# Raw edges as three bf16 parts, adjoining no-edge passes and setup casts on ScalarE in a two-layer graph attention kernel

## The chip, the cores and the metric

The kernel runs on one core of a Trainium2 chip. The metric is device time in microseconds: 1849.69 us is the median of three runs (1846.68 to 1850.27).

## The reference

N = 4096 nodes, 128 features, a sparse weighted adjacency `adj` (about 0.4% edges). Layer 0 is graph attention with 8 heads of 16 features, layer 1 an attention with one score per node; each is followed by a residual and a layer norm.

```
# layer 0
h = (x @ W.T).reshape(n, H, D)
attn = a_src[:, None, :] + a_dst[None, :, :] + adj[:, :, None] * edge_W[:, 0] + edge_b
attn = where(adj > 0, attn, -inf);  attn = where(attn >= 0, attn, 0.2 * attn)
h_out = einsum('ijh,jhd->ihd', softmax(attn, axis=1), h)
y = relu(layernorm(h_out @ fuse_W.T + fuse_b) * ln_g + ln_b)
x = layernorm(x + y)
# layer 1
e = where(adj != 0, exp(adj * (x @ H_v) - rowmax), 0)
out = layernorm(x + (e / sum(e)) @ x)
```

## The kernel before

Layer 0 takes 76% of the time and is where the change is. The target nodes are cut into 4 blocks of 1024 columns (`ib`), the source nodes into 32 tiles of 128 (partitions). The work goes in *pairs* of source tiles, 16 per block and 64 in all. A pair has 16 *slots* `s`: head `h = s // 2` and tile `q = s % 2`. One slot is one 128 x 1024 array of attention weights. Its life, engine by engine:

- TensorE builds the logits in a PSUM buffer `z_ps[q]` (two banks, one buffer per tile of the pair). For head 0 (slots 0 and 1) it puts in 4 x adj through a matmul with a scaled identity `id_4`: the **raw edges**, `raw_edges`, L428. Then for every head it adds that head's row with the **pick matmul**, `next_head`, L434, two bf16 products of 24 rows. The buffer carries the sum on from head to head, a chain that starts again from the raw edges at each pair.
- VectorE makes the **score pass**, L811: the greater of the logits and a per-source bound, minus an array `vals` that is huge where there is no edge. It is the one reader of the PSUM buffer.
- ScalarE takes the **exponential**, L587, in place.
- TensorE **gathers**, `gather`, L448: the weights times the hidden tile `h_tile` into the accumulators, eight steps `n` for heads 0 to 3 (`g = 0`) and eight for heads 4 to 7 (`g = 1`). Two tables say behind which slot's pick matmul a step stands: `LATE` puts the eight steps of the pair before's `g = 1` at slots 1 to 8, `EARLY` the eight of this pair's `g = 0` at slots 9 to 15, with two (6 and 7) at slot 15.

Ahead of a pair, `vals` is prepared for its two tiles: VectorE's **no-edge pass**, L731, gives 2^100 where adj is not above 0; GpSimd subtracts adj from it, L348; ScalarE takes an absolute value, L562, when slots 10 and 12 are done. The no-edge passes of the next pair stand in VectorE's queue just ahead of the score passes of slots 0 and 1. GpSimd also makes the **hidden tile**, `hidden`, L353 and L355, the source features times an exponential, for each tile of a pair; the gather of slot 9 needs the first.

Every engine runs its own queue in the order written; they meet in semaphores. Slot `s` of TensorE waits until score `s - 2` has been made (`score_ready`), since that frees the buffer; score `s` waits for its pick matmul (`z_mm`). SyncE reloads a buffer of `adj_in` when the raw edges and the subtraction of its tile are done.

The setup projects x, splits the q rows into three bf16 parts, sends them through DRAM and back into `q_rows`, and casts the identity and the pick matrix on VectorE (L770, L771) between the first two no-edge passes and the copies of the hidden projection (L778). TensorE's projection L411 has three buffers, and from the fourth group on waits for those copies.

## Time and profile before

| | |
|---|---|
| median of three runs | 1849.69 us |
| profiled execution | 1849.2 us, its span 1847.4 us |
| layer 0's pairs | from about 42 to 1443 us |
| VectorE busy | 1589.2 us, 86% |
| TensorE busy | 1516.2 us, 82% |
| ScalarE busy | 1498.5 us, 81% |
| GpSimd busy | 389.8 us, 21% |

Busy shares are taken over the whole span and over stages with different limits, so they do not say which wait ends last; the timeline of a single pair does. In a timeline a line is a run of like instructions: the start of the first, the time from there to the end of the last, engine, line, operation, what it writes and reads, the count, and in brackets the idle time of the engine before it and what ended it. Ends of matmuls are modelled; their starts are what the argument should rest on. PEld is TensorE's load of the stationary operand, which may run beside a matmul. A float32 matmul stands as two records, a bf16 one as one. Spans on GpSimd are rough.

### The profile page before, as it was taken

The page shows a single profiled execution, that of the slowest core. Times are in us where ns is not written, and L with a number is a line of the kernel's source. Part 1 is how long each engine was busy: PE and PEld are TensorE (multiplying, and loading weights), DVE is VectorE, ACT ScalarE, POOL GpSimd, SP SyncE. Part 2 cuts the span into 40 slices and gives each one's busy share as a digit, 9 for nine tenths or more (in the row PEclk, how much of TensorE's full clock was granted, in tenths as well). Part 3 has the DMA queues.
Part 4 walks back from the last instruction along what each step waited for, and adds up shares of the span by engine and source line. Part 5 has one row for each costly group of instructions (what it writes and reads, how often), then busy time and mean ns, then how long its engine had stood idle before and what let it go on. Part 6 is the DMA issues. An engine that isn't in the chain of part 4 may idle for free.

```text
span 1847.4 us, 37951 instructions
## 1 busy us (share of the span) xinstructions
PE 1516.2 (82%) x13078; PEld 638.7 (35%) x13078; DVE 1589.2 (86%) x1611; ACT 1498.5 (81%) x1541; POOL 389.8 (21%) x407
## 2 busy tenths in 40 slices
PE   4888888888888888888888888888888353999896
PEld 3222222222222222222222222222222132999896
DVE  4899999999999999999999999999999377676666
ACT  2889999999889999999899999998899333767765
POOL 2222222222222222222222222223222001000000
PEclk8899999999999999999999999999999787999998
DMA  4111111111111111111111111111110202787674
GB/s 147 44 57 46 45 45 45 46 46 47 58 55 45 45 45 46 46 46 47 58 55 45 45 46 46 46 45 48 60 52 23 57 0 91 259 270 255 230 259 137
DMA packets 45066, 144.73 MB, mean 78 GB/s; under 512 B 5016, under 2 KB 10008, under 8 KB 44952
## 3 DMA queue, kind: packets, MB, share of 16 engines
q1 hardware_dynamic: 44952, 143.89, 23.5%
q8 instruction: 37, 0.61, 0.1%
q10 hardware_dynamic: 64, 0.13, 0.0%
q14 instruction: 13, 0.11, 0.0%
HBM read 141.31 MB, written 2.69 MB: 78 GB/s over the span
## 4 chain that ended last, share of the span: by engine, by line
PE 39%; DVE 35%; issue 20%; ACT 2%; DVEq 2%; DMA 1%; SPq 0%; ACTq 0%; POOL 0%; POOLq 0%
DVE big L811 29%; PE ps L428 13%; PE ps L537 11%; PE ps L448 8%; PE ps L434 6%; DVEq L809 2%; ACT big L666 1%; DVE stat L963 1%; DVE big L1041 1%; ACT big L687 0%; DVE big L1061 0%; DVE big L973 0%; DVEq L811 0%; PE ps L403 0%; PE ps L411 0%
## 5 line engine op out<-in xcount | busy, mean ns | idle before, releaser
L811 DVE SCALAR_TENSOR_TENSOR big<-ps,low_d,fifth 128x1024 f32<-128x1024 f32 x1024 | 1232.6, 1276 | 89.3 <-PE ps L434 89.3
L587 ACT ACTIVATE big<-big,w_exp 128x1024 f32<-128x1024 f32 x1024 | 1151.7, 1144 | 138.4 <-DVE big L811 114.5
L448 PE MATMUL ps<-big,h_tile 128*32 128x256 f32 x8192 | 644.7, 393 | 2.3 <-ACT big L587 2.3
L434 PE MATMUL ps<-q_rows,pick_sb 24*128 24x512 bf16 x2048 | 399.6, 387 | 198.0 <-DVE big L811 198.0
L348 POOL TENSOR_TENSOR fifth<-fifth,adj_in 128x1024 f32<-128x1024 f32 x130 | 307.9, 2368 | 685.3 <-DVE fifth L731 685.3
L434 PEld LDWEIGHTS ps<-q_rows,pick_sb 24*128 24x128 bf16 x2048 | 96.2, 91 | 721.3 <-DVE big L811 595.1
L428 PE MATMUL ps<-adj_in,id 128*128 128x512 f32 x512 | 254.0, 619 | 0.0
L448 PEld LDWEIGHTS ps<-big,h_tile 128*32 128x32 f32 x8192 | 169.5, 108 | 233.4 <-issue 219.2
L537 PE MATMUL ps<-fifth,big 128*128 (+1 forms) x2048 | 237.6, 280 | 14.3 <-DVE big L1041 14.2
L537 PEld LDWEIGHTS ps<-fifth,big 128*128 128x128 f32 x2048 | 236.2, 196 | 16.4 <-issue 15.3
L1041 DVE SCALAR_TENSOR_TENSOR big<-agg,big 128x1024 f32<-128x1024 f32 x128 | 153.8, 1223 | 81.9 <-ACT big L687 81.4
L687 ACT ACTIVATE big<-agg,stat 128x1024 f32<-128x1024 f32 x128 | 156.2, 1238 | 65.7 <-PE ps L537 65.6
L562 ACT ACTIVATE fifth<-fifth 128x1024 f32<-128x1024 f32 x130 | 135.4, 1042 | 0.0
L353 POOL TENSOR_TENSOR h_tile<-hid,f_all 128x128 f32 x128 | 51.5, 402 | 369.9 <-PE ps L448 369.9
L428 PEld LDWEIGHTS ps<-adj_in,id 128*128 128x128 f32 x512 | 86.8, 189 | 102.1 <-issue 85.6
L666 ACT ACTIVATE big<-big,stat (+1 forms) x96 | 37.2, 388 | 86.7 <-DVE stat L965 86.1
L731 DVE TENSOR_SCALAR fifth<-adj_in 128x1024 f32<-128x1024 f32 x130 | 92.0, 708 | 0.3 <-issue 0.3
L387 POOL PARTITION_ALL_REDUCE out_of_range<-out_of_range x1 | 0.3, 350 | 266.5 <-DVE out_of_range L829 266.5
L520 PE MATMUL ps<-fuse_sb,adj_in 128*128 128x128 f32 x128 | 26.2, 388 | 35.3 <-DVE adj_in L979 35.3
L520 PEld LDWEIGHTS ps<-fuse_sb,adj_in 128*128 128x128 f32 x128 | 24.5, 295 | 42.5 <-DVE adj_in L979 42.5
L514 PE MATMUL ps<-agg,sel_sb 128*128 x32 | 18.2, 700 | 22.0 <-DMA agg<-z_inv_rows 22.0
L381 POOL TENSOR_TENSOR big<-fifth,rows_sb 128x512 f32 x8 | 10.1, 1265 | 88.3 <-DVE fifth L973 54.1
(108 smaller groups left out, 267.9 us busy)
## 6 DMA issues: line engine op xcount, KB each, us to landing
adj_in<-adjT SPq DMA_DIRECT2D x130, 512.0 KB, 3.4
agg<-adjT SPq DMA_DIRECT2D x128, 512.0 KB, 4.5
big<-xT SPq DMA_DIRECT2D x4, 512.0 KB, 5.6
out<-big SPq DMA_DIRECT2D x8, 256.0 KB, 4.9
big<-pick SPq DMA_DIRECT2D x1, 512.0 KB, 7.1
q_rows<-part_dram SPq DMA_DIRECT2D x2, 192.0 KB
rows_sb<-rows SPq DMA_DIRECT2D x1, 256.0 KB, 8.2
part_dram<-big SPq DMA_DIRECT2D x4, 48.0 KB
```

What stands on the lines that cost most here:

```text
L348: nc.gpsimd.tensor_tensor(vals[:, r, 0:IB], vals[:, r, IB:2 * IB], adj_in[:, r, :], ALU.subtract).then_inc(neg_ready, 1)
L428: last = nc.tensor.matmul(z_ps[:, q, b, :], id_4[:, :], adj_in[:, r, b * HALF:(b + 1) * HALF], start=True, stop=True)
L434: last = nc.tensor.matmul(z_ps[:, q, b, :], pick_sb[b * HP:b * HP + QT, h, :], q_rows[b * HP:b * HP + QT, ib * IB + b * HALF:ib * IB + (b ...
L448: last = nc.tensor.matmul(acc[c * HP:(c + 1) * HP, g, b, half * QUART:(half + 1) * QUART], h_tile[:, q, g * HG + c, :], weights[:, q, g * ...
L537: last = nc.tensor.matmul(sums1(s, t), e_all[:, q % ES, t * P:(t + 1) * P], fifth[:, bass.ds(jt * XW, F + 1)], start=False, stop=stop and ...
L562: nc.scalar.activation(vals[:, r, IB:2 * IB], vals[:, r, 0:IB], ACT.Abs, scale=1.0 / ALPHA).then_inc(abs_ready, 1)
L587: nc.scalar.activation(weights[:, q, h, :], weights[:, q, h, :], ACT.Exp, scale=w_exp[:, h:h + 1]).then_inc(weight_ready, 1)
L666: last = nc.scalar.activation(sq_all[:, col], y_all[:, col], ACT.Square, bias=ln_stat(n, 0, c, t), accum_out=ln_stat(n, 1, c, t))
L687: nc.scalar.activation(e_all[:, q % ES, :], ring[:, q, :], ACT.Exp, scale=stat[:, 4, bass.ds(jt, 1)], bias=stat[:, 5, 0:1]).then_inc(e_raw, 1)
L731: nc.vector.tensor_scalar(vals[:, r, IB:2 * IB], adj_in[:, r, :], 0.0, NO_EDGE, ALU.is_le, ALU.mult).then_inc(no_edge_ready, 1)
L811: nc.vector.scalar_tensor_tensor(out=weights[:, q, h, :], in0=z_ps[:, q, :, :].rearrange("p b n -> p (b n)"), scalar=low_d[:, bass.ds((jt ...
L1041: nc.vector.scalar_tensor_tensor(out=e_all[:, q % ES, :], in0=ring[:, q, :], scalar=0.0, in1=e_all[:, q % ES, :], op0=ALU.not_equal, op1=A ...
```

## The change

`id_4` becomes bf16. A new tile `rest` takes, for each tile of the pair, what is left of adj when its upper 16 bits are taken away. `upper` and `lower` are views of a float32 array as bf16 with a step of two elements. GpSimd's new `adj_parts` makes, in two passes, adj minus its upper half, and that minus its own upper half, which is written as bf16 into the lower half; the three parts are then upper(adj), upper(rest) and lower(rest). `raw_edges` runs three bf16 products for each of the two column halves where it ran one float32 product. `EARLY` loses slot 15: slots 13 and 14 take two steps each. VectorE's two no-edge passes stand together ahead of the score pass of slot 0. In the setup, the two casts are on ScalarE, after the third copy of the hidden projection, and the two range reductions of q on VectorE follow the making of `f_all`.

```diff
-EARLY = {9: (0,), 10: (1,), 11: (2,), 12: (3,), 13: (4,), 14: (5,), 15: (6, 7)}
+EARLY = {9: (0,), 10: (1,), 11: (2,), 12: (3,), 13: (4, 5), 14: (6, 7)}
...
-        id_4 = sb("id_4", [P, P])
+        id_4 = sb("id_4", [P, P], BF16)
+        rest = sb("rest", [P, 2, IB])
...
+        def upper(v):
+            return v.bitcast(BF16).rearrange("p (n two) -> p n two", two=2)[:, :, 1]
+        def lower(v):
+            return v.bitcast(BF16).rearrange("p (n two) -> p n two", two=2)[:, :, 0]
...
+            def adj_parts(k, r, q):
+                pool.wait_ge(adj_mm, AHEAD - 1 + k)
+                nc.gpsimd.tensor_tensor(rest[:, q, :], adj_in[:, r, :], upper(adj_in[:, r, :]), ALU.subtract).then_inc(rest_ready, 1)
+                pool.wait_ge(rest_ready, k + 1)
+                nc.gpsimd.tensor_tensor(lower(rest[:, q, :]), rest[:, q, :], upper(rest[:, q, :]), ALU.subtract).then_inc(parts_ready, 1)
...
             no_edge_minus(0, 0)
             no_edge_minus(1, 1)
+            adj_parts(0, 0, 0)
+            adj_parts(1, 1, 1)
...
                 for q in range(2):
                     no_edge_minus(kp * 2 + 2 + q, (r + 2 + q) % AHEAD)
+                adj_parts(kp * 2 + 2, (r + 2) % AHEAD, 0)
                 for q in range(2):
                     hidden(kp * 2 + q, jj * 2 + q, q)
+                adj_parts(kp * 2 + 3, (r + 3) % AHEAD, 1)
...
-            def raw_edges(m, q, r):
+            pe.wait_ge(id_ready, 2)
+            def raw_edges(kp, m, q, r):
                 pe.wait_ge(adj_arrived[r], m * 16 + 16)
-                for b in range(NH):
-                    last = nc.tensor.matmul(z_ps[:, q, b, :], id_4[:, :], adj_in[:, r, b * HALF:(b + 1) * HALF], start=True, stop=True)
+                pe.wait_ge(parts_ready, kp * 2 + q + 1)
+                for n, part in enumerate((upper(adj_in[:, r, :]), upper(rest[:, q, :]), lower(rest[:, q, :]))):
+                    for b in range(NH):
+                        last = nc.tensor.matmul(z_ps[:, q, b, :], id_4[:, :], part[:, b * HALF:(b + 1) * HALF], start=n == 0, stop=n == 2,
+                                                skip_group_check=True)
                 last.then_inc(adj_mm, 1)
...
+                if i == 2:
+                    act.wait_ge(later_in, LATER * 16)
+                    nc.scalar.activation(id_4[:, :], ident_sb[:, :], ACT.Identity, scale=4.0).then_inc(id_ready, 1)
+                    nc.scalar.copy(pick_sb[:, :, :], pick_in[0:QB]).then_inc(id_ready, 1)
...
-            dve.wait_ge(later_in, LATER * 16)
-            tick(nc.vector.tensor_scalar(id_4[:, :], ident_sb[:, :], 4.0, None, ALU.mult))
-            tick(nc.vector.tensor_copy(pick_sb[:, :, :], pick_in[0:QB]))
-            tick(nc.vector.tensor_reduce(q_range[:, 0:1], q_all, AX.X, ALU.max))
-            tick(nc.vector.tensor_reduce(q_range[:, 1:2], q_all, AX.X, ALU.min))
...
+            tick(nc.vector.tensor_reduce(q_range[:, 0:1], q_all, AX.X, ALU.max))
+            link(nc.vector.tensor_reduce(q_range[:, 1:2], q_all, AX.X, ALU.min))
...
+                    if s == 0:
+                        for n in range(2):
+                            dve.wait_ge(score_ready, SC0 + kp * SLOTS + n - 1)
+                            no_edges(m + (r + 2) // AHEAD, (r + 2 + n) % AHEAD)
                     if h == 0:
-                        dve.wait_ge(score_ready, SC0 + kp * SLOTS + q - 1)
-                        no_edges(m + (r + 2) // AHEAD, (r + 2 + q) % AHEAD)
                         dve.wait_ge(abs_ready, k + 1)
...
+            dve.wait_ge(parts_ready, STEPS + 2)
```

What stands in the queues now is shown at three places. Line numbers of the changed kernel are higher: its raw edges are L454, its pick matmul L461, its gather L475.

TensorE, the end of a pair and the start of the next, before (slots 13 to 15, then 0 and 1; `ps` is PSUM, `id` the scaled identity):

```order
L434 MATMUL ps<-q_rows,pick_sb 128x512 x2
L448 MATMUL ps<-big,h_tile 32x256 x4
L458 REGISTER_ALU
L434 MATMUL ps<-q_rows,pick_sb 128x512 x2
L448 MATMUL ps<-big,h_tile 32x256 x4
L458 REGISTER_ALU
L434 MATMUL ps<-q_rows,pick_sb 128x512 x2
L448 MATMUL ps<-big,h_tile 32x256 x8
L458 ISA
L428 MATMUL ps<-adj_in,id 128x512 x2
L434 MATMUL ps<-q_rows,pick_sb 128x512 x2
```

TensorE, the same place of the changed kernel:

```order
L461 MATMUL ps<-q_rows,pick_sb 128x512 x2
L475 MATMUL ps<-big,h_tile 32x256 x8
L485 REGISTER_ALU
L461 MATMUL ps<-q_rows,pick_sb 128x512 x2
L475 MATMUL ps<-big,h_tile 32x256 x8
L485 REGISTER_ALU
L461 MATMUL ps<-q_rows,pick_sb 128x512 x2
L485 ISA
L451 ISA
L454 MATMUL ps<-adj_in,id 128x512 x2
L454 MATMUL ps<-rest,id 128x512 x4
L461 MATMUL ps<-q_rows,pick_sb 128x512 x2
```

The eight gather matmuls that stood between slot 15's pick matmul and the raw edges are split over slots 13 and 14, and the raw edges are six matmuls where there were two.

VectorE, the start of a pair, before (`fifth` holds `vals`, `big` the weights):

```order
L731 TENSOR_SCALAR fifth<-adj_in 128x1024 [waits adj_arrived_2]
L806 ISA
L811 ISA [waits z_mm,agg_mm_0,abs_ready]
L811 REGISTER_ALU
L811 SCALAR_TENSOR_TENSOR big<-ps,low_d,fifth 128x1024
L804 REGISTER_ALU
L731 TENSOR_SCALAR fifth<-adj_in 128x1024 [waits adj_arrived_3,score_ready]
```

VectorE, the start of a pair in the changed kernel, where the no-edge pass is L762 and the score pass L841:

```order
L762 TENSOR_SCALAR fifth<-adj_in 128x1024 [waits adj_arrived_2]
L833 REGISTER_ALU
L762 TENSOR_SCALAR fifth<-adj_in 128x1024 [waits adj_arrived_3,score_ready]
L836 ISA
L841 ISA [waits z_mm,agg_mm_0,abs_ready]
L841 REGISTER_ALU
L841 SCALAR_TENSOR_TENSOR big<-ps,low_d,fifth 128x1024
```

The second no-edge pass has moved from behind the first score pass of the pair to in front of it.

GpSimd, one pair, before:

```order
L348 TENSOR_TENSOR fifth<-fifth,adj_in 128x1024 [waits no_edge_ready]
L347 REGISTER_ALU
L348 TENSOR_TENSOR fifth<-fifth,adj_in 128x1024 [waits no_edge_ready]
L352 REGISTER_ALU
L353 ISA [waits agg_mm_1]
L353 REGISTER_ALU
L353 TENSOR_TENSOR h_tile<-hid,f_all 128x8x16
L355 COPY h_tile<-f_all 128x8
```

GpSimd, the same in the changed kernel (the subtraction is L360, the hidden tile L372 and L374; the second hidden tile and the second tile's parts follow):

```order
L360 TENSOR_TENSOR fifth<-fifth,adj_in 128x1024 [waits no_edge_ready]
L359 REGISTER_ALU
L360 TENSOR_TENSOR fifth<-fifth,adj_in 128x1024 [waits no_edge_ready]
L364 REGISTER_ALU
L365 TENSOR_TENSOR rest<-adj_in 128x1024 [waits adj_mm]
L367 TENSOR_TENSOR rest<-rest 128x1024 [waits rest_ready]
L371 REGISTER_ALU
L372 ISA [waits agg_mm_1]
L372 REGISTER_ALU
L372 TENSOR_TENSOR h_tile<-hid,f_all 128x8x16
L374 COPY h_tile<-f_all 128x8
```

Two new passes stand between the subtractions and the first hidden tile, and two more, not shown, behind the second.

## Rows read from the trace of the kernel before

**Rows 1.** Page, costliest groups: line, engine, op, count | busy, mean | idle, releaser
```profile
L811 DVE SCALAR_TENSOR_TENSOR big<-ps,low_d,fifth 128x1024 f32<-128x1024 f32 x1024 | 1232.6, 1276 | 89.3 <-PE ps L434 89.3
...
L434 PE MATMUL ps<-q_rows,pick_sb 24*128 24x512 bf16 x2048 | 399.6, 387 | 198.0 <-DVE big L811 198.0
L348 POOL TENSOR_TENSOR fifth<-fifth,adj_in 128x1024 f32<-128x1024 f32 x130 | 307.9, 2368 | 685.3 <-DVE fifth L731 685.3
...
L428 PE MATMUL ps<-adj_in,id 128*128 128x512 f32 x512 | 254.0, 619 | 0.0
```

**Rows 2.** Timeline of VectorE, one pair: start, length (us), count [idle <-releaser]
```profile
599.40 13.19 DVE L811 SCALAR_TENSOR_TENSOR big<-ps,low_d,fifth 128x1024 f32<-128x1024 f32 x11
612.51 0.68 DVE L731 TENSOR_SCALAR fifth<-adj_in 128x1024 f32<-128x1024 f32 x1
614.26 1.28 DVE L811 SCALAR_TENSOR_TENSOR big<-ps,low_d,fifth 128x1024 f32<-128x1024 f32 x1 [1.06 <-PE ps L434]
615.46 0.72 DVE L731 TENSOR_SCALAR fifth<-adj_in 128x1024 f32<-128x1024 f32 x1
616.49 14.39 DVE L811 SCALAR_TENSOR_TENSOR big<-ps,low_d,fifth 128x1024 f32<-128x1024 f32 x12 [0.30 <-PE ps L434]
```

**Rows 3.** Timeline of TensorE (PEld: weight loads), end of the same pair
```profile
610.27 0.39 PE L434 MATMUL ps<-q_rows,pick_sb 24*128 24x512 bf16 x2 [0.23 <-DVE big L811]
...
610.59 1.07 PE L448 MATMUL ps<-big,h_tile 128*32 128x256 f32 x16
...
611.59 1.98 PE L428 MATMUL ps<-adj_in,id 128*128 128x512 f32 x4
...
612.12 0.19 PEld L428 LDWEIGHTS ps<-adj_in,id 128*128 128x128 f32 x1 [0.24 <-issue]
...
612.55 0.19 PEld L428 LDWEIGHTS ps<-adj_in,id 128*128 128x128 f32 x1 [0.24 <-issue]
...
613.50 0.39 PE L434 MATMUL ps<-q_rows,pick_sb 24*128 24x512 bf16 x2
...
613.82 1.98 PE L428 MATMUL ps<-adj_in,id 128*128 128x512 f32 x4
...
615.74 0.39 PE L434 MATMUL ps<-q_rows,pick_sb 24*128 24x512 bf16 x2
...
633.45 1.98 PE L428 MATMUL ps<-adj_in,id 128*128 128x512 f32 x4
```

**Rows 4.** Timeline of ScalarE, end of the same pair
```profile
610.75 1.04 ACT L562 ACTIVATE fifth<-fifth 128x1024 f32<-128x1024 f32 x1
611.70 3.21 ACT L587 ACTIVATE big<-big,w_exp 128x1024 f32<-128x1024 f32 x3
```

**Rows 5.** Timeline of GpSimd, the hidden tile
```profile
620.29 0.40 POOL L353 TENSOR_TENSOR h_tile<-hid,f_all 128x128 f32 x1 [1.66 <-PE ps L448]
620.64 0.20 POOL L355 COPY h_tile<-f_all 128x8 f32 x1
```

**Rows 6.** Timeline of the setup, all engines
```profile
20.79 1.29 DVE L731 TENSOR_SCALAR fifth<-adj_in 128x1024 f32<-128x1024 f32 x2
...
21.56 5.02 POOL L348 TENSOR_TENSOR fifth<-fifth,adj_in 128x1024 f32<-128x1024 f32 x2 [19.65 <-DVE fifth L731]
21.99 2.36 DVE L770 TENSOR_SCALAR id<-ident_sb 128x128 f32<-128x128 f32 x1
24.27 2.85 DVE L771 CAST pick_sb<-big 56x1024 bf16<-56x1024 f32 x1
...
29.53 7.28 PE L411 MATMUL ps<-proj,big 128*128 128x136 f32 x40 [13.27 <-DVE d_all L778]
...
40.51 0.42 DVE L796 TENSOR_TENSOR f_all<-f_all,w_f 128x256 f32<-128x256 f32 x1
...
44.85 12.12 DVE L811 SCALAR_TENSOR_TENSOR big<-ps,low_d,fifth 128x1024 f32<-128x1024 f32 x10
```

**Rows 7.** Page, DMA issues: count, KB each, us to landing
```profile
adj_in<-adjT SPq DMA_DIRECT2D x130, 512.0 KB, 3.4
```

More of the change, by code:

```diff
@@ L189, in gnn_kernel @@
         abs_ready = sem("abs_ready")
+        rest_ready = sem("rest_ready")
+        parts_ready = sem("parts_ready")
+        id_ready = sem("id_ready")
         adj_mm = sem("adj_mm")
@@ L459, in pair @@
                     if h == 0:
-                        raw_edges(m, q, r + q)
+                        raw_edges(kp, m, q, r + q)
                     next_head(ib, q, h)
```

## The prediction, made before the changed kernel was run

> **What bounds the kernel now.** I read the costliest groups first, to see which engine is full and what it idles for. The score pass on VectorE (L811) takes 1232.6 us of the span in 1024 instructions, and nearly all idle time before it, 89.3 us, was ended by the pick matmul L434 [rows 1]. So VectorE is the bound, apart from a hole that TensorE makes. VectorE's own timeline shows where: once per pair of source tiles. Eleven score passes run in 13.19 us, the last 1.28 long, so one starts every (13.19 - 1.28) / 10 = 1.191 us and nothing waits; then come a no-edge pass of 0.68, an idle 1.06, one score pass, a no-edge pass of 0.72, an idle 0.30, and the next run [rows 2]. 64 x (1.06 + 0.30) = 87 us: these two holes are the 89.3.
>
> Third, TensorE around the holes [rows 3]. The raw edges of slot 0 start at 611.59 and hand over to the pick matmul at 613.50: 1.91 us. 0.32 later, at 613.82, the raw edges of slot 1 start; their pick matmul is at 615.74 (1.92), and the score pass of slot 1 follows at 616.49 [rows 2], 0.75 after. From raw edges to raw edges of the next pair it is 633.45 - 611.59 = 21.86 us, and this loop closes exactly: 1.91 + 0.32 + 1.92 + 0.75 = 4.90 from raw edges to score 1; 14 x 1.191 = 16.68 from score 1 to score 15; 0.28 from score 15 to the next raw edges; sum 21.86. VectorE alone would need 16 x 1.191 + 2 x 0.65 = 20.35. The loop through TensorE is what sets the pair.
>
> Of the 0.28, half is TensorE's own: score 15 of this pair starts at 611.31 (599.40 + 10 x 1.191), and an ordinary pick matmul starts 0.15 after a score pass (610.27 against score 14 at 610.12); the raw edges come at 611.59 because slot 15 had two steps of gather, 610.59 to 611.59 [rows 3].
>
> **The change part by part.**
>
> *Six bf16 products for two fp32.* The fp32 pair is four records. Their weight loads stand 0.43 apart (612.12, 612.55), so the pair is 4 x 0.43 = 1.72 plus 0.19 for filling and handing over [rows 3]. An fp32 record is two passes over 512 columns, so a pass is 0.215; the group means say the same (619 ns against 387 for a 512-column bf16 matmul, 0.23 less) [rows 1]. Six bf16 matmuls are 6 x 0.215 + 0.19 = 1.48 us, 0.43 less, twice per pair. No row shows a moving operand read with a step of two elements. The bounds are 0.215 and 0.43 a matmul: the upper one is an fp32 record's time, since a strided bf16 row spans as many bytes as an fp32 row. I take 0.215, since the nearest row in kind is the bf16 matmul (387). At 0.43 the raw edges would take 6 x 0.43 + 0.19 = 2.77.
>
> *The gather steps of slot 15 move to 13 and 14.* A slot with two steps takes 610.27 to 611.59 = 1.32, against 1.191 that VectorE gives, so slots 13 and 14 push slot 15 back by 2 x 0.13 = 0.26. A pick matmul needs 0.75 to its score pass and starts 0.15 after the score pass before: 1.191 - 0.90 = 0.29 in hand. It just fits. In return the raw edges start 0.15, not 0.28, after score 15: 0.13 gained. If the 0.29 is not there, up to 0.1 is lost instead.
>
> *Both no-edge passes adjoin.* Same two instructions, now ahead of score 0. Two in a row took 1.29 [rows 6]. Queued behind the second are score 0 and all that follows, but score 0 has to wait for its pick matmul anyway: raw edges 0.15 after score 15, score 0 possible 1.48 + 0.75 later, at 2.38; VectorE is free at 1.20 + 1.29 = 2.49 after score 15. So score 0 is not held, the second pass now lies where VectorE idled, and no pass stands between score 0 and score 1 any more. Its wait on score 15 is met by then, and so is the one for its tile: SyncE reloads a buffer when the raw edges of the pair before release it, some 18 us ahead, and a reload lands in 3.4 [rows 7].
>
> New loop: 1.48 + 0.32 + 1.48 + 0.75 = 4.03; 16.68; 0.15. Sum 20.86, against 21.86: **1.00 us per pair**. VectorE's 20.35 is still below it, so an idle of about 0.5 stays before score 1.
>
> *Four GpSimd passes per pair.* The two subtractions of today start 0.77 after a no-edge pass starts and take 5.02 for two when both passes come together [rows 6]; ended 5.79 after the first no-edge pass. Then the parts of one tile, two passes that I price like today's subtraction at 2.37 [rows 1], with 0.1 for the wait between them: 10.6. Behind them on the queue is the hidden tile (0.35 to its copy, 0.20 for that, 0.55 in all) [rows 5]: 11.2. Waiting for that is the first gather step of slot 9. The first no-edge pass starts 1.20 after score 15 and score 1 starts 0.15 + 4.03 = 4.18 after it, so score 1 is at 2.98 on this clock and score 8 at 2.98 + 7 x 1.191 = 11.32; the pick matmul 0.15 later, the gather step 0.32 after that: 11.79. In hand 0.6, then 0.30 that a one-step slot leaves over, and 0.29 before VectorE notices: 1.2 in all, or 0.6 for each of the two passes. So up to 2.97 a pass the new work costs nothing. The bounds: no gain if the pass is faster, as it is off the loop; upward the nearest row is the 128-element product, 0.40 [rows 5], which scaled by eight is 3.2 and would cost 2 x 0.23 = 0.46 a pair. The second tile's parts end by about 17 of 20.86 and are wanted by TensorE in the next pair, with the pick matmuls and the gather queued behind that wait; VectorE's new wait for the last parts, behind its last score, is met for the same reason.
>
> *ScalarE* has room: three exponentials in a run take 3.21, at most 1.07 each, and an absolute value holds it 0.95 (610.75 to 611.70) [rows 4], so a pair needs 16 x 1.07 + 2 x 0.95 = 19.0 of 20.86.
>
> *Setup.* VectorE's cast of the identity took 2.36 us for 128 elements and that of pick 2.85, beside two GpSimd passes; a no-edge pass of 1024 elements takes 0.65 [rows 6]. They were not computing, they were waiting beside GpSimd. The Trainium skill, page "SBUF — State Buffer", section "SBUF: two separate sides", states that some forms of VectorE and any GpSimd pass share one port pair as an exclusive lock, the later of the two blocked for the whole instruction. The trace agrees with that rule: 2.36 us for 128 elements. On ScalarE the casts fall into its wait for the next hidden projection. VectorE thereby reaches its hidden copies, which let TensorE go on at 29.53, behind its no-edge passes (end 22.08) instead of behind 29.3: 7.2 us earlier. Coming back: the two range reductions (2.4 together, between 27.12, where the cast of pick ends, and 29.5) now stand behind f; four passes on GpSimd, 4 x 2.37 + 0.2 after 26.58, keep the second tile's parts back to 36.3, and with 1.48 + 0.75 score 1 back to 38.5; VectorE's way is 40.93 (the end of f) - 7.2 + 2.4 + 1.29 + 1.19 = 38.6, plus up to one GpSimd pass of 2.37 where it meets one: 41.0. I take 40.3, nearer to the upper, as several of VectorE's passes there can meet GpSimd: against 44.85 [rows 6], 4.5 gained. Bounds: 38.6 (6.3 gained), and 1.7 lost if another wait of the setup (the q rows' way through DRAM) was due only then, and the raw edges take 2.77 twice in place of 1.91.
>
> Sum: 63 boundaries x 1.00 = 63.0, setup 4.5, nothing behind the loop. The profiled execution took 1849.2 us (span 1847.4, 1.8 around it), the median of the runs 1849.7. 1849.2 - 67.5 = **1782 us**.
>
> **Rivals.**
>
> *TensorE leaves the loop.* If the raw edges take 1.22 or less, VectorE's 20.35 rules: 1.51 x 63 + 4.5 = 99.6 saved, 1750. For it: the 0.19 for filling holds part of an fp32 weight load, itself 0.19 [rows 3], and a bf16 one should be shorter. Against: six passes alone are 1.29.
>
> *GpSimd a little late*: passes of 3.0 to 3.4 us. At 3.2 it gives back 29 of the 63: about 1811.
>
> *GpSimd becomes the bound; slower than before.* Place: hidden tile before slot 9, and the next no-edge pass. Two subtractions, four passes and two hidden tiles are 7.1 + 4T per pair. From T = 3.45 this passes 20.86, and the lateness of the hidden tile, 2 x (T - 2.97), eats the 1.00 at about the same T. At T = 4.0 the pair is 23.1, 1.24 more than now: 1849 + 78 - 4 = 1923. For it: bf16 parts at a step and mixed types, no such row today. Against: the passes move the same 1024 elements and the 2.37 hardly varies. Once GpSimd still runs when the no-edge passes come, they stretch too, as the cast of the identity did [rows 6]. The Trainium skill's lock ("SBUF — State Buffer", section "SBUF: two separate sides") would make that up to one whole GpSimd pass a pair.
>
> *The strided read costs double; slower.* Raw edges 2.77: 6.61 + 16.68 + 0.15 = 23.44, 1.58 more per pair: 1849 + 100 - 4 = 1945. It turns slower from 0.30 per matmul on. For it: nothing here reads TensorE's moving side at a step. The Trainium skill, page "SBUF — State Buffer", section "Door 1: The DMA port swizzle", says that two or more accesses to a 16-byte line keep full bandwidth; bf16 at a step of two makes four, so by that rule it would be 0.215 and this rival falls. No row here shows it.
>
> *The change doesn't do what it says*: slots 13 and 14 or the extra wait take back what the products save, about 1845.
>
> **How the numbers follow.** Forecast 0.62 (its own range 1770 to 1800: setup bounds and 0.1 a pair either way); TensorE off the loop 0.12; GpSimd a little late 0.08; GpSimd the bound 0.08; double strided read 0.08; no effect 0.02. Within 0.2% (3.7 us, about what a measurement of this kernel can tell from no change): 0.03, from the last and the edge of the little-late case. Faster 0.62 + 0.12 + 0.07 = 0.81; slower 0.16. For 8 in 10 the range runs from below the VectorE bound, 1746, to 1835, past the little-late case; it leaves out the two slower ones.
>
> **What would show it.** Right: six bf16 records ending 1.48 after they start; no idle before score 0 and about 0.5 before score 1; pairs of 20.9 us; GpSimd passes near 2.4 and GpSimd busy near 1000 us; score 1 of the first pair at about 40. Wrong: idle before a score pass in the middle of a pair (the hidden tile), no-edge passes of a microsecond or more (GpSimd), or raw-edge records 0.43 apart.

## The result, and the profile after

The changed kernel takes 1783.87 us (median of four runs, 1783.29 to 1788.0) against 1849.82 of the kernel before: a ratio of 0.9652 with a 95% interval of 0.9634 to 0.9670, 66 us less. The forecast was 1782. Its profiled execution is the longest of the four, 1788.0 us with a span of 1786.2, and is compared with the span of 1847.4 before. Where executions of one kernel lie more than 1.5% apart, as those of run 3 below do, the fast ones are compared.

Page of the changed kernel, costliest groups (the columns of [rows 1]):

```profile
L841 DVE SCALAR_TENSOR_TENSOR big<-ps,low_d,fifth 128x1024 f32<-128x1024 f32 x1024 | 1232.5, 1276 | 33.5 <-PE ps L461 32.1
...
L461 PE MATMUL ps<-q_rows,pick_sb 24*128 24x512 bf16 x2048 | 399.3, 387 | 169.4 <-DVE big L841 169.4
L360 POOL TENSOR_TENSOR fifth<-fifth,adj_in 128x1024 f32<-128x1024 f32 x130 | 331.0, 2566 | 388.7 <-DVE fifth L762 388.7
```

VectorE still idles almost only for TensorE's pick matmul (32.1 of the 33.5 us), but 33.5 in place of 89.3 [rows 1]: one hole a pair is left of two. Timeline of VectorE over two pairs; it answers to [rows 2]:

```profile
605.80 1.28 DVE L762 TENSOR_SCALAR fifth<-adj_in 128x1024 f32<-128x1024 f32 x2
607.04 1.28 DVE L841 SCALAR_TENSOR_TENSOR big<-ps,low_d,fifth 128x1024 f32<-128x1024 f32 x1
608.82 17.97 DVE L841 SCALAR_TENSOR_TENSOR big<-ps,low_d,fifth 128x1024 f32<-128x1024 f32 x15 [0.50 <-PE ps L461]
626.70 1.29 DVE L762 TENSOR_SCALAR fifth<-adj_in 128x1024 f32<-128x1024 f32 x2
...
629.82 17.97 DVE L841 SCALAR_TENSOR_TENSOR big<-ps,low_d,fifth 128x1024 f32<-128x1024 f32 x15 [0.49 <-PE ps L461]
```

Score 0 follows the two no-edge passes without a wait, score 1 waits 0.50, and the other 14 run through. From score 1 to score 1 it is 629.82 - 608.82 = 21.00, the next one 20.90. TensorE at the same place (answers to [rows 3]):

```profile
604.83 0.62 PE L454 MATMUL ps<-adj_in,id 128*128 128x512 bf16 x2 [0.63 <-DVE big L841]
605.29 1.06 PE L454 MATMUL ps<-rest,id 128*128 128x512 bf16 x4
606.29 0.39 PE L461 MATMUL ps<-q_rows,pick_sb 24*128 24x512 bf16 x2
606.61 0.62 PE L454 MATMUL ps<-adj_in,id 128*128 128x512 bf16 x2
...
608.07 0.39 PE L461 MATMUL ps<-q_rows,pick_sb 24*128 24x512 bf16 x2
...
617.63 0.64 PE L475 MATMUL ps<-big,h_tile 128*32 128x256 f32 x8
...
625.84 0.62 PE L454 MATMUL ps<-adj_in,id 128*128 128x512 bf16 x2 [0.73 <-DVE big L841]
...
667.56 0.62 PE L454 MATMUL ps<-adj_in,id 128*128 128x512 bf16 x2 [0.54 <-DVE big L841]
```

Raw edges 606.29 - 604.83 = 1.46, pick 0.32, raw edges 1.46, 0.75 to score 1. GpSimd (answers to [rows 5]):

```profile
611.61 1.89 POOL L365 TENSOR_TENSOR rest<-adj_in 128x1024 f32<-128x1024 f32 x1
613.58 1.90 POOL L367 TENSOR_TENSOR rest<-rest 128x1024 bf16<-128x1024 f32 x1
615.43 0.40 POOL L372 TENSOR_TENSOR h_tile<-hid,f_all 128x128 f32 x1
615.78 0.20 POOL L374 COPY h_tile<-f_all 128x8 f32 x1
```

A parts pass is 1.9, and the hidden tile is there at 615.98, 1.65 ahead of its gather at 617.63. Where the time went is read from the first no-edge pass of the second pair and the first pass behind the last score. Before:

```profile
64.64 0.68 DVE L731 TENSOR_SCALAR fifth<-adj_in 128x1024 f32<-128x1024 f32 x1
...
1443.21 0.41 DVE L837 TENSOR_REDUCE q_range<-f_all 128x1 f32<-128x256 f32 x1
```

After:

```profile
61.80 1.29 DVE L762 TENSOR_SCALAR fifth<-adj_in 128x1024 f32<-128x1024 f32 x2
...
1379.70 0.41 DVE L868 TENSOR_REDUCE q_range<-f_all 128x1 f32<-128x256 f32 x1
```

63 pairs: 1378.57 / 63 = 21.88 before and 1317.90 / 63 = 20.92 after, 0.96 a pair, 60.7 us. Up to the first stamp 2.8 are gained. Behind the last, 404.2 before and 406.5 after: 2.3 lost. 60.7 + 2.8 - 2.3 = 61.2, the difference of the spans. That stretch behind the pairs lay between 397.9 and 405.6 in the traces of the kernels below, none of which touches it; it varies by more than the 2.3, which therefore can't be put down to the change. The four runs of the changed kernel differ in the same way: the other three took 1783.29 to 1783.95, so the 66 us of the medians and the 61.2 of the traces are not in conflict.

### The profile page after: what moved, and what is told of

Read it like the earlier page. It is cut to its first block, busy times and chain, and to the rows that moved or that the text cites. A ratio compares the mean times of both kernels' runs of the same rounds, so it can differ in the third digit from the quotient of the medians.

```text
span 1786.2 us, 38950 instructions
## 1 busy us (share of the span) xinstructions
PE 1449.4 (81%) x13334; PEld 624.9 (35%) x13334; DVE 1580.5 (88%) x1609; ACT 1499.9 (84%) x1543; POOL 897.1 (50%) x667
## 4 chain that ended last, share of the span: by engine, by line
DVE 38%; PE 33%; issue 22%; DVEq 2%; ACT 2%; DMA 1%; SPq 0%; ACTq 0%; POOL 0%; POOLq 0%
DVE big L841 33%; PE ps L564 11%; PE ps L454 11%; PE ps L461 5%; PE ps L475 5%; DVEq L839 2%; ACT big L697 1%; DVE stat L994 1%; DVE big L1072 1%; ACT big L718 0%; DVE big L1092 0%; DVE big L1004 0%; DVEq L841 0%; PE ps L434 0%; PE ps L426 0%
## 5 line engine op out<-in xcount | busy, mean ns | idle before, releaser
L841 DVE SCALAR_TENSOR_TENSOR big<-ps,low_d,fifth 128x1024 f32<-128x1024 f32 x1024 | 1232.5, 1276 | 33.5 <-PE ps L461 32.1
L475 PE MATMUL ps<-big,h_tile 128*32 128x256 f32 x8192 | 631.6, 392 | 3.0 <-ACT big L618 3.0
L461 PE MATMUL ps<-q_rows,pick_sb 24*128 24x512 bf16 x2048 | 399.3, 387 | 169.4 <-DVE big L841 169.4
L360 POOL TENSOR_TENSOR fifth<-fifth,adj_in 128x1024 f32<-128x1024 f32 x130 | 331.0, 2566 | 388.7 <-DVE fifth L762 388.7
L461 PEld LDWEIGHTS ps<-q_rows,pick_sb 24*128 24x128 bf16 x2048 | 96.2, 91 | 644.2 <-DVE big L841 559.4
L475 PEld LDWEIGHTS ps<-big,h_tile 128*32 128x32 f32 x8192 | 176.3, 108 | 230.9 <-issue 192.2
L367 POOL TENSOR_TENSOR rest<-rest 128x1024 bf16<-128x1024 f32 x130 | 246.8, 1898 | 10.2
L365 POOL TENSOR_TENSOR rest<-adj_in 128x1024 f32<-128x1024 f32 x130 | 245.9, 1892 | 0.0
L454 PE MATMUL ps<-rest,id 128*128 128x512 bf16 x512 | 137.1, 389 | 0.0
L454 PE MATMUL ps<-adj_in,id 128*128 128x512 bf16 x256 | 80.2, 394 | 40.3 <-DVE big L841 40.3
L372 POOL TENSOR_TENSOR h_tile<-hid,f_all 128x128 f32 x128 | 51.5, 402 | 89.4 <-PE ps L475 89.4
L762 DVE TENSOR_SCALAR fifth<-adj_in 128x1024 f32<-128x1024 f32 x130 | 83.6, 685 | 0.7 <-DVE q_range L824 0.7
L454 PEld LDWEIGHTS ps<-rest,id 128*128 128x128 bf16 x512 | 49.2, 96 | 67.1 <-issue 1.1
```

The costliest lines, as they stand in the source:

```text
L360: nc.gpsimd.tensor_tensor(vals[:, r, 0:IB], vals[:, r, IB:2 * IB], adj_in[:, r, :], ALU.subtract).then_inc(neg_ready, 1)
L365: nc.gpsimd.tensor_tensor(rest[:, q, :], adj_in[:, r, :], upper(adj_in[:, r, :]), ALU.subtract).then_inc(rest_ready, 1)
L367: nc.gpsimd.tensor_tensor(lower(rest[:, q, :]), rest[:, q, :], upper(rest[:, q, :]), ALU.subtract).then_inc(parts_ready, 1)
L454: last = nc.tensor.matmul(z_ps[:, q, b, :], id_4[:, :], part[:, b * HALF:(b + 1) * HALF], start=n == 0, stop=n == 2, skip_group_check=True)
L461: last = nc.tensor.matmul(z_ps[:, q, b, :], pick_sb[b * HP:b * HP + QT, h, :], q_rows[b * HP:b * HP + QT, ib * IB + b * HALF:ib * IB + (b ...
L475: last = nc.tensor.matmul(acc[c * HP:(c + 1) * HP, g, b, half * QUART:(half + 1) * QUART], h_tile[:, q, g * HG + c, :], weights[:, q, g * ...
```

## Experiments

"A pair" is the mean worked out like this from each trace.

| kernel | a pair, us | median, us | ratio to before, interval |
|---|---|---|---|
| before | 21.88 | 1849.82 | |
| after | 20.92 | 1783.87 | 0.9652 (0.9634 to 0.9670) |
| 1 waits ahead | 20.82 | 1778.68 | 0.9624 (0.9612 to 0.9637) |
| 2 gather as before | 20.99 | 1787.65 | 0.9675 (0.9662 to 0.9688) |
| 3 no-edge passes split | 24.34 | 2003.59 and 2008.20, four more up to 2066.03 | 1.0941 (1.0881 to 1.1001); by these two 1.085 |
| 4 adjoining alone, on before | 21.89 | 1849.56 | 1.0007 (0.9998 to 1.0016) |
| 5 split, filled | 21.50 | 1822.62 | 0.9860 (0.9841 to 0.9878) |
| 6 split, GpSimd behind | 20.93 | 1787.53 | 0.9665 (0.9648 to 0.9682) |
| 7 one more GpSimd pass | 21.37 | 1815.38 | 0.9812 (0.9791 to 0.9834) |
| 8 two more | 25.60 | 2080.01 | 1.1255 (1.1236 to 1.1275) |
| 9 one more, hidden tile first | 20.93 | 1787.56 | 0.9661 (0.9645 to 0.9678) |
| 10 waits ahead, hidden tile first | 20.82 | 1777.27 | 0.9621 (0.9606 to 0.9636) |
| 11 setup casts back | 20.92 | 1788.23 | 0.9671 (0.9657 to 0.9684) |
| 12 contiguous parts | 20.80 | 1775.85 | 0.9608 (0.9591 to 0.9625) |

### 1 and 2: when the raw edges start

The forecast had them 0.15 behind the start of score 15. In the trace score 15 starts 17.97 - 1.28 = 16.69 behind score 1, at 625.51, and the raw edges at 625.84: 0.33; one pair earlier the gap is 0.23. Only around a block's end, where the pairs are written out and not in a rolled loop, is it 0.15 (667.56, against score 15 at 667.41). Run 1 moves the waits of both tiles' raw edges (for the tile and for its parts) ahead of slot 15's pick matmul:

```diff
+                    if s == 15:
+                        edge_waits(kp + 1, m + (r + 2) // AHEAD, (r + 2) % AHEAD)
                     pe.wait_ge(score_ready, kp * SLOTS + s + 1)
...
             def raw_edges(kp, m, q, r):
 
-                pe.wait_ge(adj_arrived[r], m * 16 + 16)
-                pe.wait_ge(parts_ready, kp * 2 + q + 1)
```

> The changed kernel (1783.9 us), with TensorE's waits for the next pair's tiles and parts (adj_arrived, parts_ready) moved from the head of each raw-edge group to ahead of slot 15's pick matmul. Theory Q (queue): in the changed kernel the raw edges start 0.23 or 0.33 us after score 15, not 0.15 as an ordinary pick matmul does, because two more waits are worked off one after the other after score 14 has come; without them they start 0.15 to 0.2 after it, 0.1 a pair, so 5 to 8 us less: 1776 to 1779. Rival (the delay is the fill of the full array, or the loop's branch): no change, 1783 to 1785.

1778.68 us. Timelines of run 1, TensorE and VectorE (here L458 is the raw edges and L848 the score pass):

```profile
603.29 0.62 PE L458 MATMUL ps<-adj_in,id 128*128 128x512 bf16 x2 [0.54 <-DVE big L848]
...
607.29 17.97 DVE L848 SCALAR_TENSOR_TENSOR big<-ps,low_d,fifth 128x1024 f32<-128x1024 f32 x15 [0.46 <-PE ps L465]
...
624.12 0.63 PE L458 MATMUL ps<-adj_in,id 128*128 128x512 bf16 x2 [0.55 <-DVE big L848]
```

Score 15 is at 607.29 + 16.69 = 623.98, the raw edges at 624.12, 0.14 behind, in the rolled loop too, and from raw edges to raw edges it is 20.83. In the rolled pairs the two waits, both met long before, cost about 0.1 and 0.2 by turns where they stand on the loop, and nothing where TensorE idles; in the written-out pairs the same two waits cost nothing in either place. That the rolled loop has to work out the values waited for, and the written-out pairs have them as constants, would explain this; that was not tried by itself.

Run 2 gives the gather its old place, two steps at slot 15 (`EARLY` as before):

> The changed kernel with the old EARLY table (two gather steps at slot 15, one each at 13 and 14). By the prediction's step (the gather of slot 15 held the raw edges 0.13 us per pair): 63 x 0.13 = 8 us slower than the changed kernel, 1792. Theory Q (the raw edges are held by their own waits, which run off while the gather runs): 0 to 3 us slower, 1784 to 1787.

1787.65 us, 3.8 more than after, between the two expectations and with overlapping intervals, so that the traces have to tell; the raw edges start 0.27 or 0.32 behind score 15. Moving the gather bought 0.07 a pair, half of the 0.13 forecast, since in the rolled pairs the waits held the raw edges anyway. In the written-out pairs, where they hold nothing, it is 0.27 against 0.14 to 0.15: nearly the whole 0.13.

### 3 to 6: what adjoining the no-edge passes is worth

Run 3 undoes only that; run 4 does only that, in the kernel before.

```diff
-                    if s == 0:
-                        for n in range(2):
-                            dve.wait_ge(score_ready, SC0 + kp * SLOTS + n - 1)
-                            no_edges(m + (r + 2) // AHEAD, (r + 2 + n) % AHEAD)
                     if h == 0:
+                        dve.wait_ge(score_ready, SC0 + kp * SLOTS + q - 1)
+                        no_edges(m + (r + 2) // AHEAD, (r + 2 + q) % AHEAD)
```

> The changed kernel with the second no-edge pass back between score 0 and score 1. Loop theory (TensorE's raw edges set score 1): score 0 starts 2.5 us after score 15, the pass ends at 4.4, score 1 is possible at 4.3 anyway: 0 to 0.1 a pair, 1784 to 1790. Rival (the pass is paid in full where it stands between two scores): 0.65 x 63 = 41 slower, 1825.

> The kernel before with nothing but the two no-edge passes put together ahead of score 0. Loop theory: the two fp32 raw edges still set score 1 at 5.18 us after score 15, whatever VectorE does meanwhile: no change, 1848 to 1851. Rival (VectorE, the fullest engine, is the bound and the adjoining saves its idle time): up to 0.65 a pair, 1809.

Run 4: no change, as the loop said. Run 3 is far beyond every expectation: its six executions took 2003.59 to 2066.03 us, the longer the lower their mean granted clock (0.796 down to 0.744). The trace is that of the shortest, and what follows goes by the two shortest, on average 2005.9, which is 222 us more than after; the 2040 and the 256 in the expectation of run 5 go by the median of all six. The windows of run 3, of the whole pairs and of two stretches (time, then the busy time of PE, PEld, DVE, ACT and POOL with the instruction count, then PEclk, the granted clock, then DMA):

```profile
60.00:1590.00 1530.00, 1373.84 (x10806) 358.30 (x10798) 1365.98 (x1131) 1251.71 (x1141) 835.37 (x630) 0.78 0.14 43
...
154.00:156.00 2.00, 1.72 (x20) 0.41 (x18) 2.00 (x2) 1.96 (x2) 2.00 (x2) 1.00 0.14 57
156.00:158.00 2.00, 1.81 (x12) 0.41 (x12) 2.00 (x3) 1.91 (x3) 1.92 (x2) 0.51 0.00 0
```

and of after:

```profile
60.00:1380.00 1320.00, 1114.76 (x10842) 328.88 (x10838) 1288.19 (x1137) 1246.36 (x1147) 858.40 (x630) 1.00 0.16 50
```

TensorE's clock has two levels, 1.2 and 2.4 GHz, 0.50 and 1.00 in these rows. Over the pairs run 3 was granted 0.78 on average, after 1.00. How it comes to that is seen in one pair of run 3, all engines:

```profile
616.10 2.38 POOL L360 TENSOR_TENSOR fifth<-fifth,adj_in 128x1024 f32<-128x1024 f32 x1 [8.77 <-DVE fifth L762]
...
617.30 1.74 DVE L762 TENSOR_SCALAR fifth<-adj_in 128x1024 f32<-128x1024 f32 x1
...
618.02 0.39 PE L461 MATMUL ps<-q_rows,pick_sb 24*128 24x512 bf16 x2
618.34 0.64 PE L475 MATMUL ps<-big,h_tile 128*32 128x256 f32 x8
...
620.29 0.60 PE L461 MATMUL ps<-q_rows,pick_sb 24*128 24x512 bf16 x2 [1.31 <-DVE big L839]
...
621.84 0.61 PE L461 MATMUL ps<-q_rows,pick_sb 24*128 24x512 bf16 x2
```

GpSimd's subtraction starts behind the first no-edge pass and ends at 616.10 + 2.38 = 618.48. The second no-edge pass comes at 617.30 and ends at 619.04, 0.56 after GpSimd: it stood still until GpSimd was done. In every pair of this trace it ends 0.55 to 0.56 behind that subtraction. Score 1 is late by the delay, TensorE idles 1.31 us, and its next pick matmul takes 0.60 in place of 0.39: the clock has fallen to half. (The pair before this one had run at half clock for the most part; ahead of the first fall within these pairs, that of the two windows above, the idle was 0.85.) At half clock a slot of pick and gather takes TensorE 621.84 - 620.29 = 1.55, more than VectorE's 1.191, and TensorE holds the pair. In the kernel before the same two passes hardly met: the slower raw edges put the second no-edge pass at 615.46, where it took 0.72 [rows 2]. GpSimd's subtraction there:

```profile
613.27 2.36 POOL L348 TENSOR_TENSOR fifth<-fifth,adj_in 128x1024 f32<-128x1024 f32 x1 [9.54 <-DVE fifth L731]
```

It ended at 615.63, 0.17 after the no-edge pass had started and 0.55 before that pass ended.

Two kernels take the links of this chain apart. Run 5 leaves the lock and fills the hole: slot 2's gather step is issued twice more with a tile of zeros in place of the hidden tile, which adds nothing to the sums.

```diff
                             gather(kp - 1, 1, n, second, start)
+                            if s == 2:
+                                gather(kp - 1, 1, n, second, start, zero=True)
+                                gather(kp - 1, 1, n, second, start, zero=True)
```

> Based on the split kernel (after, with the second no-edge pass back behind score 0), whose time was 2040 us at a mean granted clock of 0.796. Slot 2's gather step is issued twice more with an all-zero weight tile, which adds nothing to the sums but keeps TensorE busy for about 1.1 us where it otherwise idles 0.74 to 1.31 us behind the late score 1. Theory I (that idle lets the granted clock fall, and the half clock is where most of the 256 us went): the clock stays near 0.96, the pair is the 21.5 us that the split kernel shows at full clock, so 1784 + 63 x 0.55 = about 1820 us (1805 to 1840). Rival (the clock falls for another reason, such as the shorter raw edges): the extra work is on top of half-clock matmuls, 2040 us or more at a clock near 0.8.

Run 6 leaves the order and takes the lock away: GpSimd starts behind both no-edge passes (and makes the hidden tiles ahead of the parts, to be in time).

```diff
+                pool.wait_ge(no_edge_ready, kp * 2 + 4)
                 for q in range(2):
                     no_edge_minus(kp * 2 + 2 + q, (r + 2 + q) % AHEAD)
-                adj_parts(kp * 2 + 2, (r + 2) % AHEAD, 0)
                 for q in range(2):
                     hidden(kp * 2 + q, jj * 2 + q, q)
-                adj_parts(kp * 2 + 3, (r + 3) % AHEAD, 1)
+                    adj_parts(kp * 2 + 2 + q, (r + 2 + q) % AHEAD, q)
```

> Based on the split kernel. GpSimd waits for both no-edge passes before its first subtraction, and makes each hidden tile ahead of the parts, so that the hidden tiles are not late. VectorE's second no-edge pass then has no GpSimd pass beside it. Theory L (GpSimd's subtraction stretches that pass from 0.68 to 1.2 or 1.7 us, score 1 comes late, TensorE idles, its clock falls): no-edge passes of 0.68, score 1 about 0.1 us a pair later than in after (1.21 + 0.68 = 1.89 on VectorE against 1.78 on TensorE), clock 0.96: 1790 us (1785 to 1800). Rival (the order of no-edge pass and score pass itself costs, whatever GpSimd does): 1820 us or more, or a fallen clock and about 2000.

Run 5: 1822.62 us and a pair of 21.50, with TensorE given 1.05 us a pair more to do. A window of its pairs:

```profile
600.00:660.00 60.00, 51.49 (x523) 15.88 (x523) 58.13 (x51) 54.71 (x50) 39.91 (x30) 1.00 0.18 52
```

and, in one of them, VectorE's second no-edge pass (L766) and the added matmuls, from the timelines:

```profile
602.95 1.16 DVE L766 TENSOR_SCALAR fifth<-adj_in 128x1024 f32<-128x1024 f32 x1
...
604.44 1.05 PE L475 MATMUL ps<-big,zero_cols 128*32 128x256 f32 x16
```

The pass still waits for GpSimd (1.16), the clock stays at 1.00. The pairs of run 3 that ran at full clock throughout take the same 21.50 from score 1 to score 1. So of run 3's excess of 222, some 39 us (1822.6 - 1783.9) are the lock itself and the other 183 the half clock that followed. Run 6: 1787.53 us. VectorE there:

```profile
607.69 1.28 DVE L839 SCALAR_TENSOR_TENSOR big<-ps,low_d,fifth 128x1024 f32<-128x1024 f32 x1 [0.55 <-PE ps L461]
608.89 0.69 DVE L762 TENSOR_SCALAR fifth<-adj_in 128x1024 f32<-128x1024 f32 x1
609.49 3.66 DVE L839 SCALAR_TENSOR_TENSOR big<-ps,low_d,fifth 128x1024 f32<-128x1024 f32 x3
```

With no GpSimd pass beside it the second pass takes 0.69, and score 1 follows score 0 by 1.80, against 1.78 in after. The order of the passes is worth nothing that these runs can tell (1787.53 against 1783.87, with overlapping intervals); what adjoining does is to keep the second pass clear of GpSimd.

The Trainium skill, page "SBUF — State Buffer", section "SBUF: two separate sides", states that some forms of VectorE pass and a GpSimd pass take one pair of ports as an exclusive lock: whichever starts first has it for the whole instruction, and the other is fully blocked. By that rule, if the no-edge pass is of such a form, it would run its 0.68 behind GpSimd's end, which is an estimate; the trace agrees nearly, with 0.56. The Trainium skill, page "TensorE: Matmul & The Clock Gate", section "Part 1: The HAM clock gate (the "warmup" mystery)", states that the clock is granted in full or half, by how busy TensorE has been. The traces agree on the two levels: windows at 1.00 and 0.51, pick matmuls at 0.39 and 0.61.

### 7 to 9: how late GpSimd may be

Run 7 adds one pass ahead of the first tile's parts, run 8 two (`range(2)`); run 9 is run 7 with the hidden tiles ahead of the parts, as in run 6.

```diff
+                if q == 0:
+                    for n in range(1):
+                        nc.gpsimd.tensor_tensor(spare[:, n, :], adj_in[:, r, :], upper(adj_in[:, r, :]), ALU.subtract)
                 nc.gpsimd.tensor_tensor(rest[:, q, :], adj_in[:, r, :], upper(adj_in[:, r, :]), ALU.subtract).then_inc(rest_ready, 1)
```

> After with one more 1.9 us GpSimd pass a pair, ahead of the first hidden tile (its result is not used). In after's trace the hidden tile is ready 1.65 us ahead of its gather step, and 0.24 of idle in a slot and 0.29 before VectorE notices come on top: 2.2 us in hand. Theory (this margin): no cost, 1784 us (1782 to 1788). Rival (the margin is what the prediction had, 0.6 and 1.2 in all): 0.7 to 1.3 us late a pair, 1830 to 1865 us.

> After with two more 1.9 us GpSimd passes a pair ahead of the first hidden tile. Theory (margin of 2.2 us): 3.8 - 2.2 = 1.6 us late a pair, 63 x 1.6 = 100, so 1885 us (1865 to 1905) at a clock of 0.96. Rival (a hole of TensorE of more than a microsecond in each pair lets the clock fall, as it did in the split kernel): 1950 us or more with a mean clock under 0.9.

> The kernel with one extra GpSimd pass a pair, whose time was 1815 us at a mean granted clock of 0.936, with each hidden tile made ahead of the parts instead of behind them. The same GpSimd passes run, but the hidden tile is ready several us before its gather step. Theory (the 0.2 to 0.3 us by which the hidden tile was late moved an idle of TensorE to where the granted clock fell in some pairs): clock 0.96, 1784 us (1782 to 1787). Rival (it is the extra pass itself, through its memory traffic or the parts being later): 1810 us or more, clock near 0.94.

Run 7: 1815.38 us, where the margin said 1784 and the rival 1830 or more. In most pairs the margin holds: TensorE waits 0.2 to 0.4 for the hidden tile, VectorE notices nothing, and score 1 to score 1 is 623.54 - 602.64 = 20.90 around 610 us. But in nine of the 63 pairs this happens (run 7, TensorE with the hidden tile's last step; L479 is the gather, L465 the pick matmul):

```profile
521.20 0.39 PE L465 MATMUL ps<-q_rows,pick_sb 24*128 24x512 bf16 x2 [0.23 <-DVE big L845]
521.44 0.20 POOL L378 COPY h_tile<-f_all 128x8 f32 x1
...
521.78 1.02 PE L479 MATMUL ps<-big,h_tile 128*32 128x256 f32 x8 [0.19 <-POOL h_tile L378]
...
522.73 0.61 PE L465 MATMUL ps<-q_rows,pick_sb 24*128 24x512 bf16 x2
```

The gather behind a hole of 0.19 takes 1.02 in place of 0.64: half clock, for nearly all the rest of that pair. Each of the nine takes 23.8 to 24.2 from score 1 to score 1, some 3 us more, and these 28 us are nearly all that the pairs of this trace lose, 63 x (21.37 - 20.92) = 28. In four of the nine the hole was 0.19 to 0.36; the other five follow such a pair directly, with holes of 0.75 to 0.77. Four more holes of 0.76 to 0.78 passed at full clock. That such a hole does it in one pair and not in the next is shown; what tells them apart is open.

Run 8: 2080.01 us, against 1885 by the margin. There the hole is long, and the clock falls with it:

```profile
614.40 0.39 PE L465 MATMUL ps<-q_rows,pick_sb 24*128 24x512 bf16 x2 [0.24 <-DVE big L845]
...
617.41 1.08 PE L479 MATMUL ps<-big,h_tile 128*32 128x256 f32 x8 [2.62 <-POOL h_tile L378]
...
618.43 0.61 PE L465 MATMUL ps<-q_rows,pick_sb 24*128 24x512 bf16 x2
```

By the margin some 100 of the 296 us over after would be lateness, an estimate; the other 196 go with the clock, whose mean was 0.811, but no run takes the two apart. Run 9 makes the same passes as run 7 and takes 1787.56, just past the 1782 to 1787 expected, at mean clocks of 0.957 to 0.961 in place of 0.936: it is the late hidden tile, not the extra pass.

### 10: both good moves together

> The fastest version so far (the raw edges' two waits ahead of slot 15's pick matmul, 1778.7 us) with each hidden tile ahead of the parts on GpSimd. Theory (the hidden tile was in time already, with 1.65 us in hand): no change, 1777 to 1780 us. Rival (the hidden tile's time still costs something in some pairs): under 1777 us; or, if the parts are now late for TensorE, over 1781 us.

1777.27 us, as expected no measurable difference from run 1, with the hidden tile far from its edge. This version and run 1 beat both kernels.

### 11: the setup

The casts and the range reductions go back to VectorE, where they stood (the setup part of the change, reversed).

> After with the identity's and the pick's casts and the two range reductions back on VectorE in the setup, where they stood before. From the two traces: the first pair's scores end 2.84 us earlier in after, so 1784 + 2.8 = 1787 us (1786 to 1788). The prediction's own figure for this step, 4.5, gives 1788.3 us; a rival, that the loop takes the setup's gain back, gives 1784 us.

1788.23 us, 4.4 more than after, with intervals that hold both 2.8 and 4.5. By the traces score 1 of the first pair starts at 45.06 there and at 41.60 in after, 3.5 apart. Setup of the changed kernel (VectorE and ScalarE):

```profile
19.32 0.33 ACT L600 ACTIVATE id<-ident_sb 128x128 bf16<-128x128 f32 x1
19.53 1.04 ACT L601 CAST pick_sb<-big 56x1024 bf16<-56x1024 f32 x1
...
31.57 1.24 DVE L815 SCALAR_TENSOR_TENSOR low_d<-d_all,w 128x256 f32<-128x256 f32 x1
...
33.29 1.30 DVE L819 TENSOR_SCALAR top_diag<-ident_sb,d_top 8x8 f32<-8x8 f32 x1
...
35.79 0.42 DVE L822 TENSOR_TENSOR f_all<-f_all,w_f 128x256 f32<-128x256 f32 x1
```

On ScalarE the casts take 0.33 and 1.04, on VectorE 2.36 and 2.85 [rows 6]. But the new parts passes on GpSimd now meet two other passes, which took 0.41 and 0.22 where nothing met them (run 11): 0.83 + 1.08 = 1.9 of the gain is given back.

### 12: the strided operand

The six products read one contiguous bf16 tile filled with 0.25; the kernel leaves the adjacency out of the logits, and GpSimd still makes the parts.

```diff
-                for n, part in enumerate((upper(adj_in[:, r, :]), upper(rest[:, q, :]), lower(rest[:, q, :]))):
+                for n, part in enumerate((flat, flat, flat)):
```

> After with the raw edges' six products read from one contiguous bf16 tile filled with 0.25 instead of the three strided parts, so the sums are not the adjacency's; GpSimd still makes the parts. Theory (a moving operand at a step of two elements streams at full rate): raw edges 1.46 us and products 0.215 apart as in after, 1784 us (1782 to 1788). Rival (part of the 1.46 is the strided read): raw edges shorter than 1.40 us, and with two of them in each pair's loop at least 7 us less, under 1777 us.

1775.85 us: the theory missed, the rival held in the time, with the raw edges at its edge. TensorE in run 12 (L456 is the raw edges, L463 the pick matmul):

```profile
601.00 1.47 PE L456 MATMUL ps<-flat,id 128*128 128x512 bf16 x6 [0.62 <-DVE big L843]
602.40 0.39 PE L463 MATMUL ps<-q_rows,pick_sb 24*128 24x512 bf16 x2
```

Raw edges 1.40, not 1.46, and 63 x 2 x 0.06 = 7.6 us, about the 8.0 measured. So the parts are read some 4% slower than a plain tile. Whether it is the step of two elements, or that the parts' tiles are written by GpSimd and the DMA, this run doesn't separate.

## Why the prediction was right, and where not

- *The time*, 1782 against 1783.87, and *the loop*, 1.00 a pair forecast, 0.96 found: the mechanism (TensorE's chain between two pairs sets the pair) is confirmed by run 1, which shortens only this chain, and by run 4, where VectorE's passes move and the time stays. That the total came within 2 us is in part luck: by the traces the loop gave 2.3 and the setup 1.7 us less than forecast, and one execution differs from the next by as much.
- *Raw edges 1.48*: 1.46. Two errors cancelled: filling and handing over take 1.40 - 6 x 0.215 = 0.11, not 0.19, and the strided parts 0.06 more. The rival of a double price for the step fell.
- *Raw edges 0.15 behind score 15*: this step failed. In the rolled pairs they came 0.23 and 0.33 behind it. The prediction gave half of the old 0.28 to the gather and put the second wait that the change adds ahead of the raw edges at nothing. Runs 1 and 2 show what it left out; with the waits moved the loop is 20.82, against the forecast's 20.86.
- *Two gather steps in slots 13 and 14*: they fit; 15 score passes run in 17.97 without a hole.
- *Adjoining*: score 0 isn't held and the idle before score 1 is 0.5, both as forecast. But the prediction took the move for a way to fill a hole. What it avoids, a lock with GpSimd and then a fallen clock, was named only for a GpSimd that runs late.
- *GpSimd*: 1.89 a pass, not 2.37, 1.65 in hand instead of 0.6; no cost, as forecast. The rivals' price for being late was far too small: the prediction charged the lateness alone. Counted in that way, with the margin found, run 8's two passes would cost about 100 us, and run 8 cost 296.
- *TensorE's granted clock* stands in no step. It stayed at 1.00 over the pairs, which is why the sum held. Runs 3, 7 and 8 show how near the edge is, and that the slower side was priced too low.
- *Setup 4.5*: the first pair's score 1 came 3.25 earlier (41.60 against 44.85), its end 2.8. TensorE's projection goes on 7.0 earlier, nearly as forecast (7.2). The sum had score 1 at 38.6 and put 1.7 on top for meeting GpSimd; score 1 came 3.0 behind the 38.6. The two meetings cost 1.9 of that, and the other 1.1 lies in small steps that the sum left out, half of it between the end of f and score 1: 41.60 - 36.21 = 5.39, for 2.4 + 1.29 + 1.19 = 4.88.
- *Nothing behind the loop*: within what one trace differs from the next.

## What to carry to other kernels

Where a loop is closed through TensorE, read the boundary to a tenth of a microsecond and put waits that are long met where the engine idles anyway. Before an engine gets more work, ask with which passes of VectorE it will now coincide, and whether a wait there opens a hole in TensorE: here a stall of 0.6 us a pair cost more than five times its own length, because the clock fell with it. When a kernel runs worse than its waits explain, read the granted clock by stretches before anything else.

## What was not expected of the hardware

- A hole in TensorE of 0.19 us, at a place where there was none before, was followed by half clock in one pair of run 7, while a hole of 0.78 passed at full clock in another; and matmuls with zeros of 1.05 us a pair in a hole kept the clock at 1.00 and made the kernel 183 us faster (run 5 against run 3).
- GpSimd's passes of 1024 elements with a bf16 operand take 1.89 us; the same subtraction of two float32 operands takes 2.37.
- A no-edge pass of 0.68 takes 1.16 to 1.74 in the pairs shown when it meets a GpSimd pass; in all pairs of runs 3 and 5 it ended 0.55 to 0.56 behind it.
